# Layer 0 of a two-layer gated cross-attention kernel: new order of the opening, and the values product in four column tiles

**Profiler page.** The page is one execution under the profiler, slowest core; times in us unless marked ns, Lnnn a source line. Parts: engine busy times, 40 slices in busy tenths (PEclk is TensorE's granted clock), DMA queues, the critical chain, the costliest instruction groups (busy, mean ns, idle before and its releaser), DMA issues.

```text
span 1104.6 us, 19239 instructions
## 1 busy us (share of the span) xinstructions
PE 1012.2 (92%) x6613; PEld 830.8 (75%) x6613; DVE 768.3 (70%) x1727; ACT 724.4 (66%) x1548; POOL 376.3 (34%) x508
## 2 busy tenths in 40 slices
PE   5699898365799999999999999999999999999977
PEld 2588787234588888888888888888888888888764
DVE  4876665395367777777777677777777777777775
ACT  3476667453477777776777767777777767777642
POOL 6951110135323234353233445323344532323000
PEclk9699999767599999999999999999999999999998
DMA  4000000201222112122211213121121212111100
GB/s 134 1 2 2 1 1 2 108 31 30 49 50 71 41 40 56 46 80 49 71 41 41 55 41 86 42 73 45 41 51 45 84 43 50 41 40 44 27 1 20
DMA packets 32900, 49.04 MB, mean 44 GB/s; under 512 B 5920, under 2 KB 26656, under 8 KB 32800
## 3 DMA queue, kind: packets, MB, share of 16 engines
q1 hardware_dynamic: 32800, 47.77, 16.6%
HBM read 12.49 MB, written 0.52 MB: 12 GB/s over the span
## 4 chain that ended last, share of the span: by engine, by line
PE 71%; DVE 2%; ACT 1%; issue 1%; DMA 0%; POOL 0%; SPq 0%; DVEq 0%; ACTq 0%
PE PS L965 18%; PE PS L948 12%; PE PS L977 9%; PE PS L985 9%; PE PS L978 8%; PE PS L950 3%; PE PS L994 2%; PE PS L904 2%; PE PS L906 2%; PE PS L905 2%; PE PS L927 1%; DVE negpart L1661 1%; PE PS L1058 1%; PE PS L1060 1%; ACT PU L1232 1%
## 5 line engine op out<-in xcount | busy, mean ns | idle before, releaser
L1673 DVE TENSOR_TENSOR PL<-PS,PH 123x512 fp32r<-123x512 f32 (+1 forms) x416 | 284.0, 690 | 190.0 <-ACT PH L1242 187.2
L1242 ACT ACTIVATE PH<-PS 123x512 fp32r<-123x512 f32 (+1 forms) x416 | 245.9, 600 | 213.9 <-PE PS L965 213.9
L965 PEld LDWEIGHTS PS<-ident,PU 128*123 128x123 f32 (+1 forms) x1664 | 237.0, 185 | 54.9 <-issue 23.8
L965 PE MATMUL PS<-ident,PU 128*123 128x128 f32 (+1 forms) x1664 | 261.1, 279 | 3.3 <-ACT PU L1232 2.3
L1661 DVE TENSOR_REDUCE negpart<-PS 128x1 f32<-128x804 f32 x256 | 242.1, 986 | 18.5 <-PE PS L950 17.1
L1232 ACT ACTIVATE PU<-PS,negmax 128x804 f32<-128x804 f32 (+1 forms) x256 | 235.0, 927 | 15.9 <-DVE negmax L1664 15.9
L985 PE MATMUL PS<-PL,CNH 123*128 123x512 f32 (+1 forms) x416 | 192.1, 462 | 0.1
L948 PE MATMUL PS<-KN,QN 64*128 64x402 f32 x768 | 179.5, 368 | 5.1 <-DMA QX<-QN 3.0
L950 PE MATMUL PS<-KX,QX 64*128 64x402 f32 x768 | 178.9, 366 | 0.0
L948 PEld LDWEIGHTS PS<-KN,QN 64*128 64x128 f32 x768 | 135.4, 190 | 48.9 <-issue 37.3
L977 PE MATMUL PS<-PH,CNH 123*128 123x512 f32 (+1 forms) x416 | 169.8, 408 | 0.3 <-ACT OS L1248 0.3
(11 more groups left out here) (173 smaller groups left out, 1292.0 us busy)
## 6 DMA issues: line engine op xcount, KB each, us to landing
KX<-KN SPq DMA_DIRECT2D x128, 201.0 KB, 3.0
QX<-QN SPq DMA_DIRECT2D x64, 128.0 KB, 2.3
RAW<-in_ctxN SPq DMA_DIRECT2D x4, 832.0 KB, 4.6
RAW<-in_ctxT SPq DMA_DIRECT2D x4, 804.0 KB, 4.5
AT<-in_keys SPq DMA_DIRECT2D x2, 256.0 KB, 4.0
X<-in_x SPq DMA_DIRECT2D x1, 512.0 KB, 5.8
W<-in_w SPq DMA_DIRECT2D x2, 256.0 KB, 3.9
wkraw<-in_wk SPq DMA_DIRECT2D x1, 512.0 KB, 5.4
```

The source lines that it names most:

```text
L965: last = pe.transpose(PS[0:m, 4 + n % 2, u * P:(u + 1) * P], PU[:, i % 2, u, kt * TK:kt * TK + m], ident[:, :])
L1242: a.activation(PH[0:m, n % 2, :], PS[0:m, 4 + n % 2, :], ACT.Copy).then_inc(s_ph, 1)
L1673: v.tensor_tensor(PL[0:m, n % 2, :], PS[0:m, 4 + n % 2, :], PH[0:m, n % 2, :].bitcast(F32), ALU.subtract).then_inc(s_pl, 1)
```

**Timings so far.**

| what | before |
| --- | --- |
| time, median of 3 (lowest to highest) | 1107.36 us (1106.75 to 1110.92) |
| the profiled execution: time / span | 1106.54 / 1104.6 us |
| busy in the span: TensorE, VectorE, ScalarE, GpSimd | 92%, 70%, 66%, 34% |
| values product of layer 0 (L723), 512 matmul records | 73.2 us busy |
| first values product starts / last one ends | 43.81 / 197.67 us |
| counts of a tile (L635), TensorE, twice a tile | 1.35 to 1.38 us each |
| layer 1, L948 and L950 (64-row halves of the array), busy | 179.5 and 178.9 us |
| the same two, share of the chain that ended last | 12% and 3% |

**Task.**

```python
# layer 0 attention: 4 x 256 queries, each with 64 picked context rows; 16 heads of width 8
q = (layernorm(x) @ W_q.T).reshape(b, nq, 16, 8)
c_kv = ctx @ W_kv_down.T
c_sel = c_kv[jnp.arange(b)[:, None, None], indices]
kv = (c_sel @ W_kv_up.T).reshape(b, nq, 64, 2, 16, 8)
scores = einsum('bqhd,bqkhd->bqkh', q, k) / sqrt(8)
attn = softmax(scores, axis=2)
out = einsum('bqkh,bqkhd->bqhd', attn, v).reshape(b, nq, 128)
x = x + tanh(g_xattn[0]) * (out @ W_out.T)
# then a gated feed-forward; layer 1: dense cross-attention over 1601 context rows, feed-forward
```

**Patch.**

**Opening.** The weights wk and wq are loaded once (64 KB each) and GpSimd copies them four times into place; before, the host had repeated them. The gates are loaded earlier, and ScalarE takes their tanh after the first four stores and not before all of them. GpSimd splits the picks into high and low parts; it also clears the larger V0. The first half of the first tile's counts is packed by ScalarE. The one-hot arrays are written by VectorE alone, each by a comparison of two tensors (a row of picks, repeated, against a ramp), 32 picks' columns at a time: four such pairs before the loop, twelve inside it.

**Values product.** V0 holds, for each index i of a head within its group of 4 (there are 4 groups c), the values with the other heads' columns zero. V0 is now the stationary side (32 columns) and the turned probabilities the moving side; the four groups write four 32-row parts of one PSUM bank, and the four i's accumulate there. The result comes out already turned, so the reciprocals of the sums are spread, turned and multiplied in instead. P0T has four places, not two.

```diff
-            def out0(t, hp):
-                pe.wait_ge(s_pts, 8 * t + hp + 1)
...
-                for r in range(2):
-                    h = 2 * (hp % 4) + r
-                    for kt in range(KT0):
-                        last = pe.matmul(PS[:, 4 + h // 4, (h % 4) * P:(h % 4 + 1) * P],
-                                         P0T[:, hp % 2, r, kt, :], V0[:, b * KT0 + kt, :],
-                                         start=(kt == 0), stop=(kt == KT0 - 1))
+            def out0(t, i):
+                b, bank = t // QT, 4 + t % 2
+                pe.wait_ge(s_pts, 8 * t + 2 * i + 2)
...
+                for kt in range(KT0):
+                    for c in range(GROUPS):
+                        rows = slice(GW * c, GW * (c + 1))
+                        last = pe.matmul(PS[rows, bank, 0:P], V0[:, b * KT0 + kt, i, rows],
+                                         P0T[:, (2 * i + c // 2) % 4, c % 2, kt, :],
+                                         start=(i == kt == 0), stop=(i == GH - 1 and kt == KT0 - 1))
                 last.then_inc(s_o0, 1)
...
-                    if hp:
-                        turn0(t, hp)
-                        out0(t, hp - 1)
...
+                    turn0(t, hp)
+                    if hp % 2 == 0 and t + hp:
+                        out0(t + (hp - 2) // 8, (hp - 2) % 8 // 2)
...
+            def one_hots(tp, s):
+                n = QUADS * tp + s
+                cols = slice(HIGHS * n, HIGHS * (n + 1))
+                spread = lambda row, m: row[:, cols].rearrange("p (o g) -> p o g", o=1)\
+                    .to_broadcast([P, m, HIGHS])
+                v.tensor_tensor(A[:, n, :, :], spread(high, HIGHS), ramp[:, :, :], ALU.is_equal)
+                v.tensor_tensor(Bm[:, :, cols], spread(low, LOWS), ramp[:, 0:LOWS, :], ALU.is_equal)\
+                    .then_inc(s_oh, 1)
...
-            a.wait_ge(s_gate, 16)
-            a.activation(gate[:, :], graw[:, :], ACT.Tanh).then_inc(s_tanh, 1)
+            a.preload_act_table_set("sqrt_and_others")
...
+                if n == 5:
+                    a.wait_ge(s_gate, 16)
+                    a.activation(gate[:, :], graw[:, :], ACT.Tanh).then_inc(s_tanh, 1)
...
+                    if t % 2 == 0 and t + 2 < NT and hp in (2, 4, 6, 7):
+                        one_hots(t // 2 + 1, (2, 4, 6, 7).index(hp))
```

More of the change, by code:

```diff
@@ L103, in program @@
         B2 = sb("B2", [P, P])
+        with ExitStack() as shared:
+            VG = shared.enter_context(nc.sbuf_tensor("VG", [P, KT0, P], F32))
+            packed = shared.enter_context(nc.sbuf_tensor("packed", [P, LOWS, HIGHS], F32))
+            count = shared.enter_context(nc.sbuf_tensor("count", [P, KEYS0], F32))
+            spread = shared.enter_context(nc.sbuf_tensor("spread", [P, P], F32))
+            recT = shared.enter_context(nc.sbuf_tensor("recT", [P, P], F32))
         yb = sb("yb", [P, 2, 4, P])
         wi = sb("wi", [P, 2 * F1 + FC1 * P], I32)
+        with ExitStack() as shared:
+            P0T = shared.enter_context(nc.sbuf_tensor("P0T", [P, 4, 2, KT0, P], F32))
         wf = sb("wf", [P, 2 * F1 + FC1 * P])
@@ L150, in program @@
         away = eb("away", [P, NT, PICK])
+        wkr, wqr = (away[:, 2 * n:2 * n + 2, :].rearrange("p a k -> p (a k)") for n in range(2))
         GC = eb("GC", [P, KEYS0])
@@ L232, in program @@
         s_idxf = sem("idx_float")
-        s_pk, s_pf, s_hl, s_oh, s_oh2 = (sem(n) for n in (
-            "picks_loaded", "picks_split", "high_low_ready", "first_onehots_ready", "later_onehots_ready"))
+        s_wkr, s_wqr, s_wsp = (sem(n) for n in ("wk_loaded", "wq_loaded", "weights_spread"))
+        s_pk, s_pf, s_hl, s_oh, s_ri, s_rm = (sem(n) for n in (
+            "picks_loaded", "picks_split", "high_low_ready", "onehots_ready", "ramp_counted", "ramp_ready"))
+        s_ext0 = sem("first_counts_packed")
         s_cnt, s_ext, s_ct, s_c1, s_log, s_nv, s_mask = (sem(n) for n in (
@@ L322, in program, with heads0 @@
                  (1, 7): 17, (2, 4): 18, (2, 5): 19}
+        def heads0(hp):
+            i, s = hp // 2, hp % 2
+            return [(GH * c + i, c) for c in (2 * s, 2 * s + 1)]
         def job_bank(n):
@@ L522, in mask_queries, with spread_weights @@
                     masked_group(pool, t, t % 2, g).then_inc(s_qm, 1)
[L524 to L527, removed]
+            pool.iota(ramp_i, pattern=[[1, HIGHS], [0, HIGHS]], base=0, channel_multiplier=0)\
+                .then_inc(s_ri, 1)
+            pool.wait_ge(s_ri, 1)
+            pool.tensor_copy(ramp[:, :, :], ramp_i).then_inc(s_rm, 1)
+            def spread_weights(dst, raw):
+                return pool.tensor_copy(
+                    dst[:, :, :].rearrange("p g (r w) -> p g r w", w=GW),
+                    raw[:, :].rearrange("p (g o w) -> p g o w", g=GROUPS, o=1)
+                    .to_broadcast([P, GROUPS, P // GW, GW]))
+            pool.wait_ge(s_wkr, 16)
+            spread_weights(wk, wkr).then_inc(s_wsp, 1)
+            pool.wait_ge(s_pk, 16)
+            pool.tensor_scalar(picks_f[:, 0, :], picks_i[:, :], -(LOWS - 1) / 2, 1 / LOWS, ALU.add,
+                               ALU.mult).then_inc(s_pf, 1)
+            pool.wait_ge(s_pf, 1)
+            pool.tensor_scalar(picks_f[:, 1, :], picks_f[:, 0, :], MAGIC, None, ALU.add).then_inc(s_pf, 1)
+            pool.wait_ge(s_pf, 2)
+            pool.tensor_scalar(high[:, :], picks_f[:, 1, :], MAGIC, None, ALU.subtract).then_inc(s_hl, 1)
+            pool.wait_ge(s_wqr, 16)
+            spread_weights(wq, wqr).then_inc(s_wsp, 1)
             mask_queries(0)
             mask_queries(1)
-            for a in range(HIGHS // 2, HIGHS):
-                last = later_highs(a)
-            last.then_inc(s_oh2, 1)
             for t in range(2, NT):
@@ L657, in job @@
                 elif what == "q":
+                    pe.wait_ge(s_wsp, 2)
                     pe.wait_ge(s_xnt, half + 1)
                 else:
-                    pe.wait_ge(s_w0, 16 * 5)
+                    if what == "k":
+                        pe.wait_ge(s_wsp, 1)
+                    else:
+                        pe.wait_ge(s_w0, 16 * 3)
                     pe.wait_ge(s_proe, FIRST * half + 1)
@@ L678, in _ @@
                 job(n)
-            fill_counts(0, 0, 7)
-            pe.wait_ge(s_xnt, 1)
-            fill_counts(0, 1, 6)
+                if n == FIRST - GROUPS:
+                    fill_counts(0, 0, 7)
+                if n == FIRST - GROUPS + 1:
+                    fill_counts(0, 1, 6)
             pe.wait_ge(s_proe, FIRST)
@@ L692, in scores0 @@
                     pe.wait_ge(s_t0, n - 1)
-                for r in range(2):
+                for r, (h, c) in enumerate(heads0(hp)):
                     last = pe.matmul(PS[:, hp % 2, r * KEYS0:(r + 1) * KEYS0],
-                                     QM[:, u, 2 * hp + r, :],
-                                     K0[:, (2 * hp + r) // GH, b * KEYS0:(b + 1) * KEYS0],
+                                     QM[:, u, h, :], K0[:, c, b * KEYS0:(b + 1) * KEYS0],
                                      start=True, stop=True)
@@ L710, in turn0, with turn_recip @@
                 last.then_inc(s_pt, 1)
-            def out0(t, hp):
-                pe.wait_ge(s_pts, 8 * t + hp + 1)
[L715 to L718, removed]
-                    pe.wait_ge(s_proe, len(JOBS))
-                for r in range(2):
-                    h = 2 * (hp % 4) + r
-                    for kt in range(KT0):
-                        last = pe.matmul(PS[:, 4 + h // 4, (h % 4) * P:(h % 4 + 1) * P],
-                                         P0T[:, hp % 2, r, kt, :], V0[:, b * KT0 + kt, :],
-                                         start=(kt == 0), stop=(kt == KT0 - 1))
+            def out0(t, i):
+                b, bank = t // QT, 4 + t % 2
+                pe.wait_ge(s_pts, 8 * t + 2 * i + 2)
+                if i == 0 and t >= 2:
+                    pe.wait_ge(s_on0, t - 1)
+                if t == NT // 2 and i == 0:
+                    pe.wait_ge(s_proe, len(JOBS))
+                for kt in range(KT0):
[4 more added lines that the diff above has]
+                                         start=(i == kt == 0), stop=(i == GH - 1 and kt == KT0 - 1))
                 last.then_inc(s_o0, 1)
-            def turn_out0(t):
-                pe.wait_ge(s_on0, 2 * t + 2)
+            def turn_recip(t):
+                pe.wait_ge(s_spr, t + 1)
                 if t:
@@ L779, in _ @@
                         pe.transpose(PS[0:1, 7, 0:P], flags[:, 2:3], ident[:, :]).then_inc(s_rrow, 1)
-                    if hp:
-                        turn0(t, hp)
-                        out0(t, hp - 1)
[L783 to L786, removed]
+                    turn0(t, hp)
+                    if hp % 2 == 0 and t + hp:
+                        out0(t + (hp - 2) // 8, (hp - 2) % 8 // 2)
                     if t and hp == 1:
-                        turn_out0(t - 1)
-                    if t and hp == 2:
+                        turn_recip(t - 1)
```

(117 more changed lines are left out.)

75 lines of the change are left out of this document (31 added, 44 removed).

**Predicted.** TensorE was taken to set the loop's pace before, and three engines near 15 us a tile to overlap imperfectly after. 1107.4 - 24 (loop) - 7 (opening) - 1 (tail) = 1075 us, range 1057 to 1096.

**Effect.** The kernel now needs 0.95% less time.

| | before | after |
| --- | --- | --- |
| median of 4 runs (lowest to highest) | 1107.05 us (1105.99 to 1110.92) | 1096.86 us (1094.16 to 1100.31) |
| ratio to before | 1 | 0.9905, interval 0.988 to 0.993 |
| span of the profiled execution | 1104.6 us | 1095.9 us |
| first masked maximum starts | 39.46 us | 31.87 us |
| last update of x in layer 0 starts | 199.28 us | 188.84 us |

The kernel is 10.2 us faster, and not the 32 us that I forecast. The last rows split it by the two traces: the loop begins 7.6 us sooner, as forecast (7), and takes 2.85 us less, where I had forecast 24, and 1 more for the tail. What follows layer 0, which the change doesn't touch, took 905.0 us in the trace before and 906.7 after; over all the traces here it varies from 904.6 to 907.4 us, and what varies it isn't shown. So a difference of a us or two between two traces' ends says little.

A forecast was written before the change was run, and what follows sets the result against it.

The forecast's parts named there:

- where I had forecast 24: In layer 0's loop: 3 us less for each of the 8 tiles, 24 us less in all.
- 1 more for the tail: At the end of layer 0's loop: the last tile's tail was to save 1 us.
- TensorE set the pace before: In mid-loop before: TensorE needs about 19 us a tile, against 13.2 us each for VectorE and ScalarE.
- The four column tiles run side by side, a quarter to a half of the old time: Values product, 8.5 us a tile before: a quarter to a half of that, leaving TensorE 13 to 15 us a tile.
- Three engines near 15 us: In the loop: TensorE, VectorE and ScalarE overlap imperfectly, so a tile takes 17 us and not 20.
- 18 us of VectorE's time: One-hots in the loop: twelve pairs of about 1.5 us, 2.3 us a tile, bringing VectorE to 15.5 us a tile.
- a lower clock as the way to a slower kernel: In the loop: less busy TensorE gets clock 0.66, tile about 25 us, kernel about 1140 us; slower by over 0.5%: 0.04.
- my 17: In the loop: the forecast length of a tile after the change, 17 us, applied to all 8 tiles.
- The opening saves 7 us: Before the loop: earlier stores and fewer GpSimd comparisons bring the first maximum from 39.46 to near 32 us.
- Slower, or only the opening gained (1099 us): Two rivals: lower clock in the loop, about 1140 us (slower: 0.04); column tiles one after another, 1099 us (no chance given).

**Why the prediction was wrong: the start of the loop and the column tiles' speed held, the loop's time did not.**

**The kernel is 10.2 us faster (1107.05 to 1096.86 us); I had forecast 32 us (1075), with a range of 1057 to 1096 us. The main cause of the gain is the values product in column tiles.** With the old product and its normalisation put back and all else of the change kept, the kernel took 1105.23 us: the column tiles are worth 8.4 us, and the opening with its one-hots 1.5 us. **The shortfall of 21.9 us lies in the loop**, which took 2.85 us less where I had forecast 24. Two causes of like size are shown: **the shorter product left TensorE waiting in a serial chain** of turn, product, scores, maximum and exponentials, and **VectorE's one-hots stand inside that chain**. With TensorE's scores moved one step ahead in its order, and nothing else, the changed kernel took 1089.08 us; without the one-hots in the loop it took 1089.07. Both, with the clock raised too, gave 1084.72 us: 12.1 of the 21.9 us. The other 9.7 us stay open.

- **TensorE set the pace before: right.** It was busy 23.75 of 25 us in mid-loop. The same move of the scores on the kernel before gave nothing (ratio 0.9999, interval 0.9987 to 1.0011); of its eight tiles the second and the fourth to seventh stayed within 0.1 us of what they were.
- **The four column tiles run side by side, a quarter to a half of the old time: right.** At full clock the product of a tile went from 8.5 to 2.6 us, 5.9 us less. TensorE's busy time in the loop fell by only 21.5 us, 2.7 a tile.
- **"Three engines near 15 us, passing work through two-place buffers in fixed order, will not overlap perfectly; I take 17 us a tile": the step that failed.** I took the engines' busy time, about 15 us a tile, put 2 us on top, and multiplied the difference to 20 us by 8. Tiles took 17.3 to 22.6 us, on average 19.6 for the first seven, where before it was 19.8. The 2 us stood for three things that I hadn't priced:
  - The chain's length. In the last tile two steps take 3.86 us after and 4.1 to 4.3 before (between negated maxima: 4.32, then 4.08), so the product's cut of 5.9 us a tile shortens this chain by only 0.2 to 0.5 us for two steps. The timeline shows why: before, only one step's product, 1.1 us, stood between a turn and the scores that the next revolution needs, and the other step's had its place while VectorE and ScalarE worked; now both steps' product stands there, 0.57 us. A turn, a product and the scores in the kernel before:

```profile
185.04 0.66 PE L708 MATMUL PS<-ident,P 128*128 128x128 f32 x4 [0.25 <-ACT P L1100]
...
185.54 1.14 PE L723 MATMUL PS<-V,P0T 128*128 128x128 f32 x8
...
186.66 0.48 PE L694 MATMUL PS<-K,QM 128*128 128x256 f32 x2
```

    TensorE waited 13.1 us for exponentials in the loop before and 25.0 us after. Moved scores: 7.8 us.
  - VectorE's one-hots in the loop. I had them at 18 us of VectorE's time; the timeline has twelve pairs, the durations of which add up to 15.5 us. The size was about right and the place wrong: they stand between two maxima, inside the chain, and half of their length shows in the time. Left out (the mask is then another one from the third tile on), the changed kernel took 1089.07 us, 7.8 us less.
  - The clock. The granted clock over the loop fell from 0.97 to 0.85. I had named a lower clock as the way to a slower kernel, at 1140 us; it came in stretches and cost a few us. With idle TensorE time filled by useless matmuls the clock was 0.94 and the time 1093.23 us, 3.6 us less, with intervals that overlap. In that kernel the later tiles without one-hots, at full clock, took 16.6 to 17.1 us, which is my 17; those in which one-hots are made took 20.5 to 21.4. So the 17 us held where clock and VectorE were undisturbed, and I had put it on all eight tiles.
  
  All three at once gave 1084.72 us, so they overlap. Of what is left to 1075 us, a part may lie in the steps in which counts are packed and the mask is made: in the seventh tile of the kernel with all three they take 2.6 to 3.6 us each against 1.1 to 1.8 for others. No run took these away, so that is read from the timeline and not shown.
- **The opening saves 7 us: right in place, wrong in worth.** The first maximum came at 31.87 us (forecast 32, before 39.46). Without the column tiles it comes sooner still, its negation at 29.58 and not 32.68 us; in the opening GpSimd then has no 3.5 us of clearing the larger V0, and copies the first weight at 5.05 and not 7.62 us (that this is the cause of the whole 3.1 us is not shown). But the same comparisons that left GpSimd's opening came back on VectorE in the loop: with the old product it took 166.05 us and not 159.35, which is 6.7 us of the 10.7 won by the start of the loop. I had counted the gain at the start and let the one-hots only fill VectorE's slack.
- **Slower, or only the opening gained (1099 us): not what happened,** though 1096.86 us is near the second. The opening alone is at 1105 us, not at 1099.

**What to carry to other kernels.**

When an engine that is busy 95% of the time is relieved, the next limit may be no engine's load but one revolution of the dependency chain: follow one item around the loop in the timeline (here 3.86 us for two steps) and price the saving by what it takes out of that path, not out of the engine. Then see which pieces of it stand there by program order alone; moving the scores one step ahead was worth nearly as much (7.8 us) as the whole column-tile product (8.4 us), and nothing in the kernel before. Work moved from an early, overlapped place onto an engine inside that chain can cost much of its length even where the engine is far from full: here 7.8 us for 15.5 us of comparisons, on an engine busy 115.3 of 156.5 us.

**What the runs showed of the hardware that I had not expected.**

- **VectorE's comparison took four times as long beside GpSimd.** The same 128x256 comparison took 0.28 us in the opening and 1.12 to 1.13 us four times in the loop, each time while GpSimd was masking queries; the other eight in the loop took 0.28 or 0.29. In the kernel after, VectorE first, then GpSimd:

```profile
17.21 0.28 DVE L1367 TENSOR_TENSOR Bm<-low,ramp 128x256 bf16<-128x256 bf16 x1
...
49.22 1.13 DVE L1367 TENSOR_TENSOR Bm<-low,ramp 128x256 bf16<-128x256 bf16 x1
```

```profile
47.64 4.61 POOL L365 TENSOR_TENSOR QM<-ff,sel 128x512 fp32r<-128x512 f32 x4 [10.64 <-PE PS L725]
```

  The Trainium skill, page "SBUF — State Buffer", section "SBUF: two separate sides", says that an operation of VectorE with two inputs in SBUF and one of GpSimd that reads SBUF contend for a pair of ports that whichever starts first holds for its whole instruction. The trace agrees: the extra 0.84 us is less than one of GpSimd's operations here (about 1.15 us, 4.61 / 4).

- **Going into and out of column tiles leaves a gap.** In the timeline of the last tile the weight loads of the product and of the scores behind it sat idle for 0.17 and 0.20 us at each change. Over the loop (32.68 to 189.19 us) the loads of the scores sat idle so 29 times, 7.4 us in all, where nothing that the profile shows held them; in the kernel before and in the one with the old product put back, no idle time of that kind stands before the scores or the product:

```profile
PEld PS L725 <- issue: 7.4, 29, 0.4
...
181.10 0.38 PEld L753 LDWEIGHTS PS<-P0T,V 128*32 128x32 f32 x16 [0.17 <-ACT P0T L1154]
```

  The Trainium skill, page "TensorEngine Tiling (Array Packing)", section "Key Properties", says that a change of tiling mode drains TensorE. The trace fits this with some 0.2 us at a time. What the gaps cost the kernel no run shows, and the first of the two is put down to ScalarE by the profile.

- **The clock fell at a busy share that looks high.** From 75 to 100 us TensorE is busy 22.39 of 25 us and yet the granted clock is 0.66; but half speed itself makes the same work longer (a product of 0.65 us at full clock takes 1.08), so the share after the fall says little about the load before it. Over the loop the clock was 0.97, 0.96 and 0.95 in the three kernels with the old product, 0.83 to 0.85 in the three with column tiles and no fillers, and 0.94 in the two with fillers.
